# A routed feed-forward block: 16 one-tile units in a pipeline in place of 8 rounds of two tiles

## The chip, the cores and the metric

The kernel runs on one core of a Trainium2 chip, as one program. The metric is the time of one execution on the device, in microseconds (us). Times are the median of several executions; one further execution was profiled.

## The reference, cut to what matters

The input x is 128 x 128 x 256. A gated linear attention over the first 128 tokens and a cross-attention come first; both kernels compute them with the same code. The change is in the last part, a feed-forward block on routed tokens (mixture of depths): of each of the 128 rows of the batch, 15 tokens are picked by a router, and only these pass through a small attention and a two-layer network.

```python
weights = (x @ router_w)[..., 0] + router_b[0]
topv, topi = jax.lax.top_k(weights, k)          # k = 16
sel_idx = jnp.sort(topi[:, :kc], axis=1)         # kc = 15
x_sel = x[bidx, sel_idx]; w_sel = weights[bidx, sel_idx]
hn = rmsnorm(x_sel, ln1)
q = rope(heads(hn @ wq), pos_sel); kk = rope(heads(hn @ wk), pos_sel); v = heads(hn @ wv)
sc = jnp.einsum('bhqd,bhkd->bhqk', q, kk) / np.sqrt(hd) + m_sel[:, None]
o = jnp.einsum('bhqk,bhkd->bhqd', jax.nn.softmax(sc, -1), v).transpose(0, 2, 1, 3).reshape(b, kc, d) @ wo
x1 = x_sel + o
x2 = x1 + jax.nn.gelu(rmsnorm(x1, ln2) @ w1) @ w2
return out_with(x2 * w_sel) + x * (1.0 - sel_mask)   # scattered back; the result is added to x
```

There are 16 heads of 16 columns; the network is 1024 wide.

## The kernel before, in words

Everything that changes is in `tail_phase`. A tile is 8 batch rows with 16 slots each, 128 rows of 256 columns; there are 16 tiles. All data is in 32-bit floats. Each engine has its own list of instructions, in the order in which the code writes them, and engines wait for each other by counting semaphores (`done`, `used`). There is no planner.

First DVE forms the router's weights, finds the largest 16 per batch row (L1383 to L1390) and turns them into row numbers (L1396). SP stores the indices to memory (L1249) behind the loads of mask, norms and all six weights (L1242 to L1247), and loads them back broadcast, one tile at a time (L1229). POOL gathers the picked rows by indirect DMA: two tiles into `first` (L1265), and, after two stores of x_out have freed the space, 14 into `later` (L1269).

Then eight rounds of two tiles follow (`turns`, L1197): round 0 written out, rounds 1 to 6 as a loop (`Fori`, L1200), round 7 written out. Each step in a round is written as `for w in range(W2)`, so both tiles pass it before the next step. The steps of a round are: projections of q, k, v (PE, L1571), rotation by sine and cosine tables (DVE, L1458 to L1464), transposes (PE, L1556), copies out of the accumulators (ACT L1340, DVE L1470), scores as 64 small 32x32 matmuls per tile (PE, L1589), mask, maximum, subtraction (DVE, L1478 to L1483), exponential (ACT, L1346), transpose and sum (DVE, L1488, L1489), the weighing of the values as 64 small matmuls (PE, L1603), division (DVE, L1496), transpose, output projection (PE, L1612), residual and sum of squares (DVE, L1500, L1503), the power -1/2 (POOL, L1278), scaling by the norm (DVE, L1507), transpose, widening to 1024 (PE, L1621), GELU (ACT, L1358), narrowing (PE, L1629), residual and blend (DVE, L1514, L1518), scatter (POOL, L1292). In between stand steps of the next round: its masks (PE L1544 and L1551, ACT L1317, DVE L1444), its first norm (DVE L1427 to L1437, POOL L1276, L1278), and the scaling of the rows that are not picked (ACT, L1328), which SP stores as x_out (L1235).

Of the kernel before, what the change touches and what calls it, by code (L numbers as in the profile page):

```python
# [14 lines left out]
P = 128  # L15
# [1070 lines left out]
def tail_weights(nc, ctx, hbm, tiles):  # L1086
# [3 lines left out]
        "outside": [P, 32], "odd_scale": [P, 2], "mhalf": [P, 2]}  # L1090
# [13 lines left out]
def tail_phase(nc, hbm, rows, W, x_rows, ln3_dot, ident, row_dma, row_count, x_store, x_out):  # L1104
# [5 lines left out]
    W2 = 2  # L1110
    with ExitStack() as ctx:
        sb = lambda name, shape, dt=F32: ctx.enter_context(nc.sbuf_tensor(name, shape, dt))
        sem = lambda name: ctx.enter_context(nc.semaphore(name))
        router, router_b, iota_p, own_turn, tile_of, row_base, inv_freq, outside, odd_scale, mhalf = (
            W[n] for n in "router router_b iota_p own_turn tile_of row_base inv_freq outside odd_scale mhalf".split())
# [10 lines left out]
        ln = sb("f_ln", [P, 2, D])  # L1126
        mask = sb("f_mask", [P, 4, P])
# [9 lines left out]
        now_row = sb("f_now_row", [P, W2], U32)  # L1137
# [6 lines left out]
        sin_cos = sb("r_sin_cos", [P, 2, tiles, HD // 2])  # L1144

        first = sb("f_first", [P, W2, ROW_W])
        later = x_rows[:, 0:tiles - W2, :]
        idx_b = sb("f_idx_b", [P, W2, P])
        sel = sb("f_sel", [P, W2, P])
        wts = sb("f_wts", [P, W2, HEADS, 32])  # L1150
        hidden = sb("f_hidden", [P, W2, FC, P])
        xo = sb("f_xo", [P, W2, D])
        xs = sb("f_xs", [P, W2, D])
        hn = sb("f_hn", [P, W2, D])
        hT = sb("f_hT", [P, W2, DC, P])
        vt = sb("f_vt", [P, W2, D])
        qk = sb("f_qk", [P, W2, 2 * D])
        qz = sb("f_qz", [P, W2, 2, DC, P])
        kT = sb("f_kT", [P, W2, DC, P])
        m1 = sb("f_m1", [P, W2, P])  # L1160
        mk = sb("f_mk", [P, W2, 32])
        ss = sb("f_ss", [P, W2, 2])
        rs = sb("f_rs", [P, W2, 2])
        mx = sb("f_mx", [P, W2, HEADS])
        den = sb("f_den", [P, W2, HEADS])
        ps = ctx.enter_context(nc.psum_tensor("f_ps", [P, W2, 4, 512], F32))
# [10 lines left out]
        gathered = [sem("r_gathered_a"), sem("r_gathered_b")]  # L1177
        ang_done = sem("r_ang_done")
        sin_done = sem("r_sin_done")

        mask_dma = sem("f_mask_dma")
        ln_dma = sem("f_ln_dma")
        late_dma = sem("f_late_dma")
        names = ("sel_v m1_ps m1_a xs_v base_v ss_v rs_v rs_p hn_v msk_ps mk_v z_a hT_ps hT_a qk_ps v_ps rot_v "
                 "sub_v rope_v vt_a qkT_ps qz_a kT_v sc_ps add_v mx_v sc_v ex_a den_v pt_v inv_v pv_ps o_v oT_ps oT_a "
                 "wo_ps x1_v ss2_v rs2_v rs2_p hn2_v h2T_ps h2T_a w1_ps ge_a w2_ps xo_v proc_v now_p").split()
        S = {n: sem("f_" + n) for n in names}
        pool_tally = sem("f_pool_tally")
        pe_tally = sem("f_pe_tally")
        idx_dma = [sem("f_idx_dma0"), sem("f_idx_dma1")]  # L1190
        base_dma = [sem("f_base_dma0"), sem("f_base_dma1")]
# [3 lines left out]
        ROUNDS = tiles // W2  # L1195

        def turns(body, eng):  # L1197

            body(0, False)
            with eng.Fori(1, ROUNDS - 1) as i:  # L1200
                body(i, False)
            body(ROUNDS - 1, True)

        def done(eng, name, i, w):

            eng.wait_ge(S[name], i * W2 + w + 1)

        def used(eng, name, i, w):

            need(eng, S[name], (i - 1) * W2 + w + 1)  # L1210

        def bank(w, b, lo=0, hi=512):
            return ps[:, w, b, lo:hi]

        def flat(t, w):
            return t[:, w].rearrange("p c s -> p (c s)")

        def slot_rows(i, w):

            if isinstance(i, int) and i == 0:  # L1220
                return first[:, w]
            return later[:, bass.ds((i - 1) * W2 + w, 1), :].rearrange("p a d -> p (a d)")

        @block.sync
        def _(sp):
            def slots_of(i):
                for w in range(W2):
                    used(sp, "sel_v", i, w)
                    sp.dma_start(idx_b[:, w, :], scratch_idx[bass.ds((i * W2 + w) * P, P)].partition_broadcast(P)).then_inc(idx_dma[w], 16)  # L1229

            def kept(i):
                for w in range(W2):
                    done(sp, "z_a", i, w)
                    first_row = (i * W2 + w) * ROWS_PER_TILE
                    sp.dma_start(x_out.rearrange("b t d -> t b d")[:, bass.ds(first_row, ROWS_PER_TILE), :],  # L1235
                                 x_all[:, bass.ds(first_row, ROWS_PER_TILE), :]).then_inc(base_dma[w], 16)

            def body(i, last):
                if not last:
                    slots_of(i + 1)  # L1240
                    kept(i + 1)
            sp.dma_start(mask[:], hbm["ffn_mask"]).then_inc(mask_dma, 16)  # L1242
            for k in range(2):
                sp.dma_start(ln[:, k, :], hbm[f"L0_ffn_ln{k + 1}"].partition_broadcast(P)).then_inc(ln_dma, 16)
            loads = ((w_q, "L0_ffn_wq"), (w_k, "L0_ffn_wk"), (w_v, "L0_ffn_wv"), (w_o, "ffn_wo_by_head"), (w_1, "L0_ffn_w1"), (w_2, "L0_ffn_w2"))
            for dst, name in loads:
                sp.dma_start(dst[:], hbm[name].rearrange("(c p) n -> p c n", p=P)).then_inc(late_dma, 16)  # L1247
            sp.wait_ge(top_done, 1)
            sp.dma_start(scratch_idx.rearrange("(b r) -> b r", r=SLOTS), picked[:, 0]).then_inc(scratch_out, 16)  # L1249
            sp.wait_ge(scratch_out, 16)  # L1250
            slots_of(0)
            kept(0)
            turns(body, sp)
            for w in range(W2):
                sp.wait_ge(base_dma[w], 16 * ROUNDS)
                sp.wait_ge(out_dma[w], 16 * ROUNDS)

        @block.gpsimd
        def _(eng):
# [4 lines left out]
            for w in range(W2):  # L1264
                eng.indirect_dma_start(first[:, w], None, x_store, bass.IndirectOffsetOnAxis(ap=row_of[:, 0, w:w + 1], axis=0)).then_inc(gathered[0], 16)  # L1265
            for w in range(W2):
                eng.wait_ge(base_dma[w], 16)
            for i in range(W2, tiles):
                eng.indirect_dma_start(later[:, i - W2], None, x_store, bass.IndirectOffsetOnAxis(ap=row_of[:, 0, i:i + 1], axis=0)).then_inc(gathered[1], 16)  # L1269

            def rms(i, k, squares, mean, scale, scale_used):
                for w in range(W2):
                    done(eng, squares, i, w)
                    used(eng, scale_used, i, w)
                    settle(eng, pool_tally)
                    eng.tensor_scalar(rs[:, w, k:k + 1], ss[:, w, k:k + 1], 1.0 / D, RMS_EPS, ALU.mult, ALU.add).then_inc(S[mean], 1)  # L1276
                    done(eng, mean, i, w)
# [445 lines left out]
```

## Time and profile before

| | |
|---|---|
| median of 3 runs (lowest, highest) | 1839.43 us (1838.29, 1840.61) |
| the profiled execution | 1838.03 us, span 1836.2 us |
| busy share of the span | PE 87%, PEld 71%, DVE 77%, ACT 64%, POOL 48% |
| mean granted clock of TensorE | 0.927 of full speed |
| feed-forward block | from about 1418 us to the end |

PE is the matmul engine, PEld its weight loads, which overlap the matmuls. In the trace a 32-bit matmul of the program shows as two records, a transpose as one. The shares are means over three phases; what the change is worth is read from the last one. "issue" as a cause means that the engine waited for nothing that the profile shows.

### The profile page before, as it was taken

How to read it: one execution, taken by the hardware profiler on the slowest of the kernel's cores; microseconds unless marked ns; L12 is line 12 of the kernel's file. 1: busy time of each engine (PE TensorE's matmuls, PEld its weight loads, DVE VectorE, ACT ScalarE, POOL GpSimd, SP SyncE). 2: the span in 40 equal slices, each digit the busy share in tenths (PEclk: the TensorE clock that was granted, in tenths of full speed). 3: DMA queues.
4: the chain of work that ended last, by engine and by line, in shares of the span. 5: the costliest groups of instructions: out<-in, count | busy, mean ns of one | idle time of the engine just before them, and what ended most of it. 6: DMA issues, size and time to landing. Idle time of an engine off the chain costs nothing. (4 is left out here: it accounts for less than half of the span.)

```text
span 1836.2 us, 74236 instructions
## 1 busy us (share of the span) xinstructions
PE 1601.5 (87%) x27857; PEld 1307.8 (71%) x27857; DVE 1411.3 (77%) x2952; ACT 1173.6 (64%) x2598; POOL 878.6 (48%) x1846
## 2 busy tenths in 40 slices
PE   6999999978999999999999999999995277888886
PEld 5888888856777777777777777777774166777775
DVE  5999999955889999999999999999997144444443
ACT  4666666636877777777777777777774243444442
POOL 4666666624555555555555555555553301111110
PEclk9999999978999999999999999999997577877787
DMA  5530000000111111111111111111111501111110
GB/s 152 157 104 0 0 0 0 0 12 19 31 36 35 35 35 35 35 35 35 35 35 35 35 35 35 35 35 35 35 33 38 170 29 53 54 65 66 57 56 7
DMA packets 73118, 79.24 MB, mean 43 GB/s; under 512 B 8097, under 2 KB 63458, under 8 KB 73058
## 3 DMA queue, kind: packets, MB, share of 16 engines
q1 hardware_dynamic: 71522, 74.31, 13.2%
q0 software_dynamic: 1536, 4.10, 0.7%
q8 instruction: 42, 0.69, 0.2%
q14 instruction: 18, 0.15, 0.0%
HBM read 42.60 MB, written 35.92 MB: 43 GB/s over the span
## 5 line engine op out<-in xcount | busy, mean ns | idle before, releaser
L853 DVE TENSOR_REDUCE a_nmax<-a_psM 128x8 bf16<-128x1024 f32 x256 | 311.3, 1216 | 73.6 <-PE a_psM L989 73.5
L782 ACT ACTIVATE a_pT<-a_psE 128x1024 f32<-128x1024 f32 x256 | 248.1, 1021 | 44.0 <-PE a_psE L1017 37.9
L792 ACT ACTIVATE a_parts<-a_psO,a_half_rows 128x256 f32<-128x256 f32 x512 | 200.9, 475 | 79.6 <-PE a_psO L1029 79.6
L860 DVE RECIPROCAL a_rden<-a_parts 128x256 f32<-128x256 f32 x128 | 222.7, 1740 | 6.2 <-POOL a_parts L695 6.1
L684 POOL TENSOR_SCALAR a_qz_bf<-a_qz 128x1024 bf16<-128x1024 f32 x64 | 67.9, 1060 | 238.2 <-ACT a_qz L752 217.1
L695 POOL TENSOR_TENSOR a_parts<-a_parts 128x512 f32<-128x512 f32 x128 | 162.6, 1271 | 28.9 <-ACT a_parts L792 28.9
L340 DVE TENSOR_TENSOR g_X<-g_X,g_fac 128x256 f32<-128x256 f32 (+1 forms) x384 | 153.6, 400 | 0.8
L1011 PE MATMUL a_psE<-a_qz,a_kT 32*128 32x256 f32 x2048 | 148.6, 403 | 3.6
L974 PE MATMUL a_psE<-a_w_v,a_cT 128*128 128x256 f32 x512 | 128.7, 394 | 25.9 <-ACT a_pT L782 25.9
L709 POOL TENSOR_TENSOR a_prod<-x_rows,a_router 128x512 f32<-128x512 f32 x64 | 81.5, 1273 | 143.0 <-DVE x_rows L875 143.0
L1039 PE MATMUL a_psE<-a_w_o,a_oT 128*128 128x256 f32 x512 | 141.3, 399 | 7.2 <-DVE x_rows L875 5.1
L989 PE MATMUL a_psM<-a_k_bf,a_qz_bf 32*128 32x128 bf16 x2048 | 101.4, 217 | 47.9 <-POOL a_k_bf L678 25.4
L1029 PE MATMUL a_psO<-a_pT,a_v 128*32 128x128 f32 x4096 | 140.1, 278 | 0.0
L1029 PEld LDWEIGHTS a_psO<-a_pT,a_v 128*32 128x32 f32 x4096 | 105.2, 110 | 42.7 <-issue 42.6
L752 ACT ACTIVATE a_qz<-a_psA,a_qb_cols,a_odd_scale 128x256 f32<-128x256 f32 x256 | 123.7, 563 | 18.1 <-PE a_psA L957 18.1
L957 PE MATMUL a_psA<-a_hT,a_w_q 128*128 128x256 f32 x512 | 130.4, 398 | 0.7 <-ACT a_hT L744 0.7
L974 PEld LDWEIGHTS a_psE<-a_w_v,a_cT 128*128 128x128 f32 x512 | 92.5, 190 | 47.1 <-ACT a_pT L782 36.9
L989 PEld LDWEIGHTS a_psM<-a_k_bf,a_qz_bf 32*128 32x128 bf16 x2048 | 61.0, 93 | 88.8 <-issue 53.7
L966 PE MATMUL a_psE<-a_cT,a_w_k 128*128 128x256 f32 x512 | 121.0, 379 | 0.0
L427 PE MATMUL g_psP<-g_hT,g_w_qkg 128*64 128x128 f32 x1536 | 111.2, 281 | 4.2 <-DMA g_level_mask<-in_level_mask 1.8
L1011 PEld LDWEIGHTS a_psE<-a_qz,a_kT 32*128 32x128 f32 x2048 | 96.7, 186 | 24.6 <-issue 23.0
L869 DVE TENSOR_TENSOR a_oT<-a_parts,a_rden 128x256 f32<-128x256 f32 x128 | 102.3, 799 | 13.2
(190 smaller groups left out, 3730.5 us busy)
## 6 DMA issues: line engine op xcount, KB each, us to landing
x_store<-x_rows SPq DMA_DIRECT2D x64, 260.0 KB, 2.8
x_rows<-in_x SPq DMA_DIRECT2D x64, 256.0 KB, 2.8
a_cT<-in_ctx_turned SPq DMA_DIRECT2D x64, 256.0 KB, 2.7
out_x<-x_rows SPq DMA_DIRECT2D x16, 1024.0 KB, 4.5
f_w<-in_L_ffn_w SPq DMA_DIRECT2D x2, 1024.0 KB, 9.1
f_idx_b<-scratch_idx SPq DMA_DIRECT2D x16, 64.0 KB, 4.9
a_w_q<-in_L_xattn_Wq SPq DMA_DIRECT2D x1, 256.0 KB, 3.5
a_w_k<-in_L_xattn_Wk SPq DMA_DIRECT2D x1, 256.0 KB, 3.9
```

The lines of the kernel that those rows point to most:

```text
L340: eng.tensor_tensor(o, a, f, ALU.mult).then_inc(level_done if k < 5 else X_done, 1)
L695: eng.tensor_tensor(parts[:, 0], parts[:, 0], parts[:, 1], ALU.add).then_inc(joined, 1)
L782: eng.activation(pT[:, r, 2 * pair:2 * pair + 2], psE[:, 2 * pair:2 * pair + 2].rearrange("p q (k t) -> p q k t", k=4), ACT.Exp).then_inc( ...
L792: last = eng.activation(parts[:, odd, what], psO[:, odd * 2 * P:(odd + 1) * 2 * P], ACT.Copy, scale=half_rows[:, half:half + 1])
L853: eng.tensor_reduce(out, psM[:].rearrange("p q (k s) -> p q k s", k=4), AX.X, ALU.max, negate=True).then_inc(nmax_done, 1)
L860: eng.reciprocal(rden[:], parts[:, 0, 1]).then_inc(rden_done, 1)
L957: last = eng.matmul(psA[:, m * 2 * P:(m + 1) * 2 * P], w_q[:, ch, m * P:(m + 1) * P], hT[:, ch], start=ch == 0, stop=ch == DC - 1)
L974: last = eng.matmul(psV[:, r * D:(r + 1) * D], cT[:, parity, ch, r, :], w_v[:, ch, :], start=ch == 0, stop=ch == DC - 1)
L989: last = eng.matmul(psM[:, b, k * P:(k + 1) * P], qz_bf[rows, parity, odd, ch, r, :], k_bf[rows, parity, ch, r, :], start=True, stop=True)
L1011: eng.matmul(psE[:, q, ch * 2 * P:(ch + 1) * 2 * P], kT[rows, parity, ch, r, :], qz[rows, parity, :, ch, r, :], start=ch == 0, stop=False, ...
L1029: last = eng.matmul(psO[32 * q:32 * q + 32, (2 * odd + ch) * P:(2 * odd + ch + 1) * P], v1[:, parity, r, 8 * ch + 2 * q + odd, :], pT[:, r ...
L1039: last = eng.matmul(psC[:, 0:D], oT[:, r, ch, :], w_o[:, ch, :], start=ch == 0, stop=ch == DC - 1)
```

## The change

The rounds become 16 units of one tile. Each engine runs bodies i from -2 to 16, all written out, with no loop; a body holds early steps of unit i + 2, middle steps of unit i + 1 and i, and late steps of unit i - 1. The accumulators become six separate tensors (`psA` to `psE`) that the steps share. The masks of all 16 units are formed ahead of the bodies, in four groups of four tiles. The first norm no longer scales the rows: its weights `ln1` are multiplied into w_q, w_k and w_v by POOL, and its factor per row goes into the sine and cosine tables and into the copy of the values; `ln2` goes into w_1. The first gathers are four tiles in place of two. Scaling and storing of unpicked rows are split into groups of 2, 4 and 2 rows.

The diff, cut to the order of the work and the new steps (the removed lines are in the code above; the other step functions hold the same operations as before, for one tile):

```diff
+        def bodies(body):
+
+            for i in range(-LEAD, tiles + DRAIN):
+                body(i, lambda k: 0 <= i + k < tiles)
...
+            for dst, name in ((w_q, "L0_ffn_wq"), (w_k, "L0_ffn_wk"), (w_v, "L0_ffn_wv")):
+                sp.dma_start(dst[:], hbm[name].rearrange("(c p) n -> p c n", p=P)).then_inc(qkv_dma, 16)
             sp.wait_ge(top_done, 1)
...
+            sp.dma_start(idx_b[:, 0:CHUNK], scratch_idx[0:CHUNK].partition_broadcast(P)).then_inc(idx_dma[0], 16)
+            sp.dma_start(w_o[:], hbm["ffn_wo_by_head"].rearrange("(c p) n -> p c n", p=P)).then_inc(w_o_dma, 16)
+            sp.dma_start(idx_b[:, CHUNK:], scratch_idx[CHUNK:].partition_broadcast(P)).then_inc(idx_dma[1], 16)
+            sp.dma_start(w_1[:], hbm["L0_ffn_w1"].rearrange("(c p) n -> p c n", p=P)).then_inc(w_1_dma, 16)
+            sp.dma_start(w_2[:], hbm["L0_ffn_w2"].rearrange("(c p) n -> p c n", p=P)).then_inc(w_2_dma, 16)
+            for u in range(tiles):
...
+            def body(i, on):
+                if on(0):
+                    second_factor(i)
+                if on(-1):
+                    scatter(i - 1)
+            for u in range(FIRST):
+                gather(u)
+            eng.wait_ge(qkv_dma, 48)
+            for wt_ in (w_q, w_k, w_v):
+                for ch in range(DC):
+                    last = eng.tensor_scalar(wt_[:, ch], wt_[:, ch], ln_cols[:, 0, ch:ch + 1], None, ALU.mult)
+            last.then_inc(qkv_p, 1)
+            first_factor(0, 0, FIRST)
+            eng.wait_ge(w_1_dma, 16)
+            for ch in range(DC):
+                last = eng.tensor_scalar(w_1[:, ch], w_1[:, ch], ln_cols[:, 1, ch:ch + 1], None, ALU.mult)
+            last.then_inc(w_1_p, 1)
+            eng.wait_ge(base_dma[0], 16)
+            eng.wait_ge(base_dma[1], 16)
+            for u in range(FIRST, tiles):
+                gather(u)
+            first_factor(1, FIRST, tiles)
+            bodies(body)
...
+            def values(u):
...
+                eng.activation(vt[:, u % 2], psC[:, 0:D], ACT.Copy, scale=rs1[:, u:u + 1]).then_inc(S["vt_a"], 1)
...
+            def body(i, on):
+                if on(0):
+                    outputs_turned(i)
+                if on(1) and i >= 1:
+                    kept(i + 1, 0, 2)
+                if on(2):
+                    rows_turned(i + 2)
+                if on(1):
+                    queries(i + 1)
+                    if i >= 1:
+                        kept(i + 1, 2, 6)
+                if on(0):
+                    second_turned(i)
+                if on(1):
+                    exponent(i + 1)
+                if on(0):
+                    gelu(i, 0)
+                    gelu(i, 1)
+                if on(2):
+                    values(i + 2)
...
+            def scale_tables(part, lo, hi):
...
+                eng.wait_ge(sin_done, part + 1)
+                eng.wait_ge(rs1_done, part + 1)
+                shape = [P, 2, hi - lo, HD // 2]
+                eng.tensor_tensor(sin_cos[:, :, lo:hi], sin_cos[:, :, lo:hi], rs1[:, lo:hi].unsqueeze(1).unsqueeze(3).broadcast_to(shape), ALU.mult).then_inc(scaled_v, 1)
...
+            def attended(u):
...
+                eng.tensor_tensor(x1[:], psA[:, 0:D], xs[:, u % 4], ALU.add).then_inc(S["x1_v"], 1)
+                done(eng, "x1_v", u)
+                used(eng, "rs2_p", u)
+                done(eng, "rope_v", min(u + 1, tiles - 1))
+                eng.tensor_tensor_reduce(junk, x1[:], x1[:], 1.0, 0.0, ALU.mult, ALU.add, ss[:, u % 2:u % 2 + 1]).then_inc(S["ss_v"], 1)
...
+            def body(i, on):
+                if on(2):
+                    centred(i + 2)
+                if i == -2:
+                    scale_tables(0, 0, FIRST)
+                if on(0):
+                    masked(i)
+                if on(-1):
+                    second_norm(i - 1)
+                if on(0):
+                    maxima(i)
+                    lowered(i)
+                if on(1):
+                    rotated(i + 1)
+                if on(0):
+                    weights_turned(i)
+                    normalised(i)
+                    unselected(i)
+                if on(1):
+                    keys(i + 1)
+                if on(-1):
+                    fed(i - 1)
+                if on(0):
+                    attended(i)
+                if on(-1):
+                    processed(i - 1)
+                if i == 0:
+                    eng.wait_ge(gathered[2], 16 * 4)
+                    eng.wait_ge(gathered[3], 16 * 8)
+                    angles(1, FIRST, tiles, later)
+                if i == 2:
+                    scale_tables(1, FIRST, tiles)
+            eng.wait_ge(gathered[0], 32)
+            eng.wait_ge(gathered[1], 32)
+            angles(0, 0, FIRST, first)
             select(0)
-            layer_norm(0)
-            eng.wait_ge(ln_dma, 32)
-            first_norm(0)
-            turns(body, eng)
+            select(1)
+            masks(0)
+            select(2)
+            masks(1)
...
+            masks(2)
+            masks(3)
...
+            def body(i, on):
+                if on(2):
+                    turn_rows(i + 2)
+                if on(1):
+                    turn_keys(i + 1)
+                if on(0):
+                    turn_outputs(i)
+                if on(-1):
+                    narrow(i - 1)
+                if on(1):
+                    turn_queries(i + 1)
+                if on(0):
+                    project_out(i)
+                if on(1):
+                    scores(i + 1)
+                if on(2):
+                    project(i + 2)
+                if on(0):
+                    turn_second(i)
+                if on(2):
+                    values(i + 2)
+                if on(0):
+                    widen(i)
+                if on(1):
+                    weigh(i + 1)
...
+            mask_rows(0)
+            mask_rows(1)
             mask_columns(0)
-            turn_rows(0)
-            eng.wait_ge(late_dma, 96)
-            turns(body, eng)
+            mask_rows(2)
+            mask_columns(1)
+            mask_rows(3)
```

The first place is PE's queue in the steady part: one loop round from the weighing on, before (x128 and x64 are matmuls of two tiles and of one; `f_ps` is the one accumulator tensor),

```order
L1603 MATMUL f_ps<-f_vt,f_wts 32x16 x128
L1556 MATMUL f_ps<-ident,f_qz 128x128 x4
L1612 MATMUL f_ps<-f_w_o,f_hT 128x256 x4
L1556 MATMUL f_ps<-ident,f_hn 128x128 x4
L1621 MATMUL f_ps<-f_hT,f_w 128x128 x32
L1551 MATMUL f_ps<-f_sel,f_m 32x32 x8
L1629 MATMUL f_ps<-f_w,f_hidden 128x256 x16
L1556 MATMUL f_ps<-ident,f_hn 128x128 x4
L1200 REGISTER_ALU
L1200 COMPARE_AND_BRANCH
```

and, of the same engine, one body of the change, from the weighing to the next one (`f_xs` rows, `f_qk` keys or queries, `f_o` outputs, `f_h` second norm, `f_work` GELU results or softmax weights):

```order
L1705 MATMUL f_psA<-f_vt,f_work 32x16 x64
L1647 MATMUL f_psC<-ident,f_xs 128x128 x2
L1647 MATMUL f_psB<-ident,f_qk 128x128 x2
L1647 MATMUL f_psD<-ident,f_o 128x128 x2
L1746 MATMUL f_psE<-f_w,f_work 128x256 x8
L1647 MATMUL f_psD<-ident,f_qk 128x128 x2
L1719 MATMUL f_psA<-f_w_o,f_oT 128x256 x2
L1692 MATMUL f_psE<-f_kT,f_qz 32x32 x64
L1662 MATMUL f_psB<-f_w_q,f_hT 128x256 x2
L1662 MATMUL f_psB<-f_w_k,f_hT 128x256 x2
L1647 MATMUL f_psD<-ident,f_h 128x128 x2
L1667 MATMUL f_psC<-f_w_v,f_hT 128x256 x2
L1735 MATMUL f_psE<-f_h2T,f_w 128x128 x16
```

Between the output projection (L1719) and the second norm's transpose (`f_h`, L1647) there now stand the scores of the next unit and the projections of the one after it; before, the transposes (L1556) follow the output projection (L1612) directly.

The second place is POOL's queue at the start, before (`f_rs` is the first norm's factor),

```order
L1265 DMA f_first<-x_store,r_row_of 128x260 x2
L1269 DMA x_rows<-x_store,r_row_of 128x260 x14
L1276 TENSOR_SCALAR f_rs<-f_ss 128x1
L1278 TENSOR_TENSOR f_rs<-f_rs,t_mhalf 128x1
L1276 TENSOR_SCALAR f_rs<-f_ss 128x1
```

and now:

```order
L1277 DMA f_first<-x_store,r_row_of 128x260 x4
L1310 TENSOR_SCALAR f_w_q<-f_w_q,t_ln_cols 128x256 x2
L1310 TENSOR_SCALAR f_w_k<-f_w_k,t_ln_cols 128x256 x2
L1310 TENSOR_SCALAR f_w_v<-f_w_v,t_ln_cols 128x256 x2
L1282 TENSOR_SCALAR r_square<-r_square 128x4
L1284 TENSOR_TENSOR r_rs<-r_square,t_mhalves 128x4
L1315 TENSOR_SCALAR f_w<-f_w,t_ln_cols 128x1024 x2
L1277 DMA x_rows<-x_store,r_row_of 128x260 x12
L1282 TENSOR_SCALAR r_square<-r_square 128x12
L1284 TENSOR_TENSOR r_rs<-r_square,t_mhalves 128x12
```

The factor (`r_rs`) of the first four tiles now stands ahead of the other gathers, and the scalings of w_q, w_k, w_v and w_1 (`f_w`) stand there too.

## Rows read from the trace of the kernel before

**Rows 1.** Stretches: one loop round, the last round. Columns: stretch, length, busy PE..POOL (x), clock, DMA.

```profile
1653.50:1697.81 44.31, 37.36 (x681) 31.91 (x681) 20.52 (x50) 18.87 (x37) 5.58 (x12) 0.77 0.17 56
...
1785.75:1836.20 50.45, 34.27 (x657) 29.66 (x656) 16.94 (x37) 10.24 (x17) 5.18 (x10) 0.81 0.05 17
```

**Rows 2.** Chain of waits in that loop round: start, us, what.

```profile
1672.24 3.66 PE f_ps L1612 x8
...
1676.78 0.04 issue
...
1678.19 0.65 POOL f_rs L1278
```

**Rows 3.** Timeline of PE in that round: start, us, line, out<-in, xcount, idle before.

```profile
1654.44 1.03 PE L1571 MATMUL f_ps<-f_w_k,f_hT 128*128 128x256 f32 x4
1655.31 1.03 PE L1571 MATMUL f_ps<-f_w_v,f_hT 128*128 128x256 f32 x4
...
1658.76 0.60 PE L1556 MATMUL f_ps<-ident,f_qk 128*128 128x128 f32 x4
...
1661.12 2.55 PE L1589 MATMUL f_ps<-f_kT,f_qz 32*32 32x32 f32 x256
...
1667.40 3.61 PE L1603 MATMUL f_ps<-f_vt,f_wts 32*32 32x16 f32 x256 [1.30 <-DVE f_wts L1488]
...
1679.95 9.23 PE L1621 MATMUL f_ps<-f_hT,f_w 128*128 128x128 f32 x64
...
1689.38 7.17 PE L1629 MATMUL f_ps<-f_w,f_hidden 128*128 128x256 f32 x32
```

**Rows 4.** Stretches by granted clock, PE alone: stretch, length, PE busy, clock, DMA.

```profile
1643.01:1663.49 20.48, 18.73 (x358) 1.00 0.28 96
1663.49:1683.97 20.48, 15.34 (x313) 0.50 0.00 0
```

**Rows 5.** Timeline of PE in the round ahead of the loop.

```profile
1481.16 1.27 PE L1589 MATMUL f_ps<-f_kT,f_qz 32*32 32x32 f32 x87 [1.88 <-issue]
...
1489.39 1.47 PE L1603 MATMUL f_ps<-f_vt,f_wts 32*32 32x16 f32 x93 [1.63 <-issue]
```

**Rows 6.** DMA queues, 1476 to 1492, then 1609.36 to 1653.5: packets, MB, share.

```profile
q8 instruction: 4, 0.07, 1.8%
...
q1 hardware_dynamic: 2353, 2.21, 14.9%
```

**Rows 7.** Waits, loop's first pass, then last round: us, times, longest.

```profile
PE f_ps L1603 <- issue: 3.3, 2, 1.7
...
PE f_ps L1589 <- issue: 2.5, 1, 2.5
...
PE f_ps L1589 <- issue: 2.0, 1, 2.0
...
PE f_ps L1603 <- issue: 1.0, 1, 1.0
```

**Rows 8.** Start: timeline of POOL and DVE; one row of the chain of waits.

```profile
1427.87 1.21 POOL L1265 DMA_INDIRECT f_first<-x_store,r_row_of  x1 [8.87 <-DVE r_row_of L1396]
...
1435.01 0.18 DVE L1405 TENSOR_TENSOR r_ang<-f_first,t_inv_freq 128x16 f32<-128x16 f32 x1 [8.03 <-DMA f_first<-x_store,r_row_of]
...
1445.80 0.95 POOL L1269 DMA_INDIRECT x_rows<-x_store,r_row_of  x1 [0.30 <-issue]
...
1436.11 7.65 DMA out_x<-x_rows
```

**Rows 9.** Timeline of PE: the first projection.

```profile
1465.39 2.05 PE L1571 MATMUL f_ps<-f_w_q,f_hT 128*128 128x256 f32 x4 [0.29 <-DVE f_mk L1444]
```

**Rows 10.** Groups by line and form, the loop round: busy us, mean ns, idle before.

```profile
L1481 DVE TENSOR_REDUCE f_mx<-f_qk 128x16 f32<-128x512 f32 x2 | 1.4, 688 | 0.1
...
L1346 ACT ACT_TABLE_LOAD x1 | 1.3, 1283 | 0.0
```

**Rows 11.** Chain of waits at the end.

```profile
1823.06 6.92 PE f_ps L1629 x32
```

More of the change, by code:

```diff
@@ L1231, in kept @@
[L1231 to L1241, printed above, removed]
@@ L1258, in _ @@
+            for u in range(tiles):
+                sp.wait_ge(base_dma[u], 16)
+            for w in range(2):
+                sp.wait_ge(out_dma[w], 16 * (tiles // 2))
         @block.gpsimd
@@ L1263, in _ @@
             eng.wait_ge(row_of_done, 1)
[L1264 to L1277, printed above, removed]
-                    eng.tensor_tensor(rs[:, w, k:k + 1], rs[:, w, k:k + 1], mhalf[:, 0:1], ALU.pow).then_inc(S[scale], 1)
@@ L1370, in _ @@
+            kept(0, 0, ROWS_PER_TILE)
+            kept(1, 0, ROWS_PER_TILE)
+            table(0, 0, FIRST)
+            for c in range(4):
+                mask_copy(c)
+            bodies(body)
         @block.vector
         def _(eng):
-            tile = lambda i, w: i * W2 + w
             c = Chain(eng, route_v, 0)
@@ new lines, in turned, with turn_rows, project @@
+                    last = eng.transpose(out[:, ch * P:(ch + 1) * P], src[:, ch * P:(ch + 1) * P], ident[:])
+                return last
+            def turn_rows(u):
+                done(eng, "xs_v", u)
+                need(eng, S["vt_a"], u)
+                turned(psC, xs[:, u % 4]).then_inc(S["hT_ps"], 1)
+            def project(u):
+                done(eng, "hT_a", u)
+                need(eng, S["kT_v"], u)
+                if u == 0:
+                    eng.wait_ge(qkv_p, 1)
+                for wt_, lo in ((w_q, 0), (w_k, D)):
+                    for ch in range(DC):
+                        last = eng.matmul(psB[:, lo:lo + D], hT[:, ch, :], wt_[:, ch, :], start=ch == 0, stop=ch == DC - 1)
+                last.then_inc(S["qk_ps"], 1)
@@ new lines, in values, with turn_keys, turn_queries @@
+            def values(u):
+                for ch in range(DC):
+                    last = eng.matmul(psC[:, 0:D], hT[:, ch, :], w_v[:, ch, :], start=ch == 0, stop=ch == DC - 1)
+                last.then_inc(S["v_ps"], 1)
+            def turn_keys(u):
+                done(eng, "rope_v", u)
+                turned(psB, qk[:, D:2 * D]).then_inc(S["tk_ps"], 1)
+            def turn_queries(u):
+                done(eng, "rope_v", u)
+                need(eng, S["oT_a"], u)
+                turned(psD, qk[:, 0:D]).then_inc(S["tq_ps"], 1)
@@ new lines, in turn_outputs, with project_out @@
+            def turn_outputs(u):
+                done(eng, "o_v", u)
+                need(eng, S["h2T_a"], u)
+                turned(psD, o[:]).then_inc(S["oT_ps"], 1)
+            def project_out(u):
+                done(eng, "oT_a", u)
+                if u == 0:
+                    eng.wait_ge(w_o_dma, 16)
+                for ch in range(DC):
+                    last = eng.matmul(psA[:, 0:D], oT[:, ch, :], w_o[:, ch, :], start=ch == 0, stop=ch == DC - 1)
+                last.then_inc(S["wo_ps"], 1)
```

646 lines of the change are left out of this document (303 added, 343 removed).

## The prediction

> **What bounds the kernel now.** I read the stretches first [rows 1]. The first projection of the feed-forward starts at 1465.39 [rows 9], and eight rounds of two tiles follow; one in the loop takes 44.3 us, the last, with what comes after it, 50.5. In the loop round PE is busy 37.4 us, DVE 20.5, ACT 18.9, POOL 5.6. So PE is nearest to a bound, and two things hold it back: it idles 7 us, and its clock is 0.77 in the mean. The chain of waits [rows 2] says where it idles: after the output projection the chain leaves PE for DVE and POOL (the power of the second norm) before the next transpose. Each step of a round is done for both tiles before the next step, so PE's queue holds nothing else meanwhile.
>
> PE's pieces in one round [rows 3] give the work of a tile at the full clock. Projections start 0.87 us apart, so q, k and v cost 2.6; four transposes take 0.60, so ten (rows, keys, queries, outputs, second norm) cost 1.5; scores 2.55 / 2 = 1.3; weighing 3.61 / 2 = 1.8; narrowing (w_2) 7.17 / 2 = 3.6. The output projection took 3.66 for two tiles [rows 2], but at the low clock; it has the shape of one projection, so 0.9. Widening (w_1) took 9.23, of which the 4.0 us until 1683.97 ran at the low clock [rows 4]: 9.23 - 2.0 for two, 3.6 for one. Sum: 15.3 us of PE per tile, against the (1829.98 - 1465.39) / 16 = 22.8 us that a tile takes now [rows 9, 11].
>
> **The clock.** The granted clock is 1.00 for 20.5 us (the rest of widening, narrowing, the next projections, scores), then 0.50 for 20.5 us (weighing, output projection, second norm) [rows 4]. Just before it fell PE had run transposes and 32x32 matmuls [rows 3]; it rose 4 us into widening. The low level costs a round 2.0 on widening, 1.9 on the output projection and about 1.5 on eight transposes: 5.4 us, 2.7 per tile.
>
> **First-run code.** The round ahead of the loop is straight-line code. In it PE stops in the middle of the scores for 1.88 us and in the middle of the weighing for 1.63, with "issue" as the cause [rows 5]; these pieces go at 1.27 / 87 = 15 ns per matmul. In those 16 us an instruction queue moves 4 packets, 0.07 MB; for a round inside the loop no such queue is listed [rows 6], and PE has no such stop. The loop's first pass lost 2.5 + 3.3 us so, the last round, written out again, 2.0 + 1.0 [rows 7]. That is 12.3 us for six tiles: 2.1 per tile of code that runs for the first time. The change writes all 16 units out, so each unit is such code.
>
> **The change, part by part.**
>
> *Start.* Now PE's first projection waits behind POOL, where 14 gathers, 1.25 us each, queue behind a store of x_out that lands at 1443.8, and the first norm's factor behind the gathers [rows 8]. After the change the factor goes into the sine tables and the values' rows, so transposes and projections need only gathered rows. The new chain: POOL starts at 1427.87, four gathers are issued by 1432.6; rows now land 4.7 us after the second issue (1430.3 to 1435.01); with fewer weight bytes ahead I take 4, 1436.5. Twelve small DVE steps at 0.21 (0.18 in [rows 8] and a gap): 1439. Then DVE forms all masks ahead of unit 0: a selection 0.7; four mask-row matmuls of 512 columns at the low clock, each like the first projection's four passes of 256 [rows 9], 2.0; four groups of 16 column matmuls, 0.6 each; copies and hops 1.4: 12.5, so 1451.5. Centring, transposes, copy: 2. The first projection starts at **1453.5** (1449 if half of the mask rows run at the full clock, 1458 if copies and columns overlap with nothing). Gain 12.
>
> What else moves there is covered. On SP only w_q, w_k and w_v stay ahead of the indices' store; w_o, w_1 and w_2 go behind it and ahead of the stores of x_out. From 1427 on SP's queue holds 3.5 MB of loads and 2 MB of stores, at the 0.3 MB per us of today's start (estimate: a 1 MB store took 7.65 us beside another [rows 8]) 18 us: gathers 4 to 15 wait for the stores until about 1446, are issued by 1461 and land by 1464. DVE waits for them at the end of its body 0, near 1479: 15 us of cover; were it gone, each us late would cost one. POOL's six scalings of w_q, w_k, w_v have from 1432.6 to 1453, the two of w_1 until widening near 1483; they stand ahead of the gathers, whose stores land no earlier.
>
> *A full body.* PE 15.3, and twelve changes of piece at 0.05 (hops in the chain are about 0.04 [rows 2]): 15.9. First-run code 2.1. The clock: the stretches without wide matmuls become shorter (weighing, a stop and three transposes 4.6 us; scores and a stop 3.2), but come twice per tile, so I take three quarters of today's loss, 2.0, with 0 and 2.7 as ends. **Body: 20.0 us** (18.0 to 20.7).
>
> Does anything else bind? From scores to weighing: mask, maximum, subtraction, transpose 0.69 each for 512 columns [rows 10], so about 0.42 for the 256 of the second norm, and 2.2 for the rotation (two passes over 512, two over 256; the exponential runs beside it), hops: 5.9. Behind it PE has projection 1.7, transposes 0.3, values 0.9, widening 3.6: 6.5. Covered by 0.6; a stop on PE lengthens the cover. Output projection to second transpose: two steps on DVE 0.9, the mean and the power on POOL 0.9 [rows 2], one step on DVE 0.4, hops: 2.5, behind scores and projection, 3.0. DVE has 10 us of work in 20. ACT loads its tables for exponential and GELU once per tile (1.28 each [rows 10]) and splits GELU: 9.4 + 1.5 = 11 of 20. The masks leave the bodies (0.9 of PE per tile), and so do the first norm and the row-number copies; SP stores the same 16 MB and loads indices twice, not 16 times; POOL scatters after each unit as before. All of this I cost at nothing: the cover is PE's 20 us.
>
> *Fill and drain.* Bodies -2 to 0 hold three tiles' projections, two scores and weighings, one output projection, one widening, 18 transposes: 21 us at the full clock; 6 for the low clock of the start, 4 for first-run code, 2 for changes of piece, 7 of serial waits (rotation 2.2, query copies 0.9, softmax 2.7 beyond the next projection, normalising and copy 1.2): 40. Body 14 has no projection ahead: 17.1. Body 15 has nothing behind its second norm: 12.5. Body 16: half a GELU and narrowing, 3.9. From narrowing's end to the span's end 6.2 as now (1829.98 to 1836.2 [rows 11]).
>
> **Sum:** 1453.5 + 40 + 13 x 20.0 + 17.1 + 12.5 + 3.9 + 6.2 = 1793.2. The profiled execution lasts 1.8 us longer than its span (1838.03 against 1836.2): **1795 us**. The median of the three runs shown lies 1.4 us above that execution. About 0.2% (3.7 us) can be told from no change.
>
> **The rivals.**
>
> A. *First-run code costs nothing*: PE is fed from ahead, no stops, and half of the clock's losses go with them. Body 16.9, fill 6 less: 1795 - 15.5 x 3.1 - 6 = **1741**. For it: not every packet stops PE (four in [rows 6], two stops in [rows 5]). Against: all three stretches of such code [rows 5, 7]. Chance 0.10. The Trainium skill, Runtime: NRT & Kernel Launch, section Instruction fetch mechanics, states this rule: the sequencer streams a long program by itself in 16 KiB blocks, crossing a block is mostly hidden, and kernels prefer full unrolling. The trace agrees on the block (0.07 MB in 4 packets), not on the hiding (1.88 us).
>
> B. *The chain from scores to weighing becomes the bound*, its cover being 0.6: a late table load or a DVE step queued at the wrong place puts 1.5 us into each body: 1795 + 15.5 x 1.5 = **1818**. Against: DVE and ACT idle half the time. Chance 0.10.
>
> C. *The clock stays low*, since in every unit 32x32 matmuls, transposes and stops part the wide pieces. Wide work and transposes (12.2 of the 15.3) double: body 30, fill 12 longer: 1795 + 15.5 x 10 + 12 = **1962**, slower. For it: today 0.50 holds for 20 us of each round. Against: it rose in widening, and each unit has that and narrowing. It decides from a body of 22.8 on, that is where (22.8 - 18.0) / 12.2 = 39% of that work runs low; today 22% does. Chance 0.06.
>
> **The numbers.** The forecast has 0.74. The range goes from a body of 18.0 (1764, less 2 for the start) over one of 20.7 (1806) on to B with a late start and some: 1762 to 1830; outside lie A, C and a little of the forecast. Faster: forecast, A, B, less the forecast's worst end, 0.93; within 0.2%: 0.02; slower: 0.05, nearly all of C.
>
> **What would show it.** PE's first projection near 1453; 20 us from one widening to the next; 15 to 25 stops of 1 to 2.6 us in scores or weighing under "issue", and instruction packets all along; a clock that dips about weighing and returns in narrowing or widening, 0.8 to 0.95 in the mean; PE waiting for DVE and ACT under 1 us per body. Wrong would be a body under 17.5 (A), PE waiting in each body for the transposed weights or the second norm (B), or 0.5 through widening and narrowing (C).

## The result, and the profile after

The changed kernel takes **1729.31 us** (median of 5 runs, 1725.69 to 1744.78) where the kernel before, beside it, takes 1838.4: a ratio of 0.9415, 95% interval 0.9394 to 0.9436. It is faster, as forecast, but 66 us below the forecast of 1795 and outside its range (1762 to 1830); rival A's 1741 is nearest. The first profiled execution is the slowest of its runs (1744.78, span 1743.0), so a second one of the same file (span 1727.69, time 1729.57, run e5 below) stands beside it. In it the stretches are as follows; they go from the routing to the first projection, through the fill (bodies -2 to 0), bodies 1 to 13, body 14, and the rest. Columns: stretch, length, busy PE, PEld, DVE, ACT, POOL (x instructions), clock, DMA share, GB/s.

```profile
1419.82:1455.00 35.18, 11.32 (x151) 6.35 (x151) 11.52 (x43) 12.28 (x23) 23.42 (x21) 0.60 0.74 233
...
1455.00:1485.35 30.35, 23.91 (x601) 19.88 (x601) 18.90 (x46) 9.60 (x18) 7.99 (x9) 0.89 0.11 29
1485.35:1689.27 203.92, 195.25 (x4291) 171.72 (x4290) 114.92 (x260) 137.53 (x248) 27.24 (x39) 0.97 0.21 73
1689.27:1703.20 13.93, 12.10 (x324) 10.45 (x316) 6.68 (x15) 10.27 (x19) 2.01 (x3) 1.00 0.26 86
1703.20:1727.69 24.49, 15.31 (x80) 13.21 (x72) 3.76 (x10) 2.45 (x5) 2.99 (x4) 0.79 0.16 54
```

Thirteen bodies take 204 us, 15.7 each; the forecast had 260. Body i holds the scores of tile i + 1. The loop round of two tiles [rows 1] took 44.31 at a clock of 0.77, with PE idle for 7 us. Now PE is busy 96% of the time at 0.97. In the slower first execution, single bodies from scores to scores:

```profile
1529.72:1544.35 14.63, 14.57 (x330) 12.92 (x330) 8.79 (x21) 10.54 (x20) 2.14 (x3) 1.00 0.24 82
1544.35:1562.93 18.58, 16.44 (x330) 14.15 (x330) 8.97 (x21) 10.53 (x20) 2.03 (x3) 0.91 0.19 66
```

There are two kinds of body. The first kind, 14.63 us, is PE's own work with nothing added; this is its PE timeline (start, us, line, out<-in, xcount):

```profile
1529.72 1.29 PE L1692 MATMUL f_psE<-f_kT,f_qz 32*32 32x32 f32 x128
1530.94 1.13 PE L1662 MATMUL f_psB<-f_w_q,f_hT 128*128 128x256 f32 x4
1531.90 1.03 PE L1662 MATMUL f_psB<-f_w_k,f_hT 128*128 128x256 f32 x4
1532.77 0.38 PE L1647 MATMUL f_psD<-ident,f_h 128*128 128x128 f32 x2
1532.99 1.03 PE L1667 MATMUL f_psC<-f_w_v,f_hT 128*128 128x256 f32 x4
1533.85 3.73 PE L1735 MATMUL f_psE<-f_h2T,f_w 128*128 128x128 f32 x32
1537.52 1.26 PE L1705 MATMUL f_psA<-f_vt,f_work 32*32 32x16 f32 x128
1538.73 0.41 PE L1647 MATMUL f_psC<-ident,f_xs 128*128 128x128 f32 x2
1538.98 0.38 PE L1647 MATMUL f_psB<-ident,f_qk 128*128 128x128 f32 x2
1539.31 0.44 PE L1647 MATMUL f_psD<-ident,f_o 128*128 128x128 f32 x2
1539.59 3.62 PE L1746 MATMUL f_psE<-f_w,f_work 128*128 128x256 f32 x16
1543.04 0.38 PE L1647 MATMUL f_psD<-ident,f_qk 128*128 128x128 f32 x2
1543.26 1.03 PE L1719 MATMUL f_psA<-f_w_o,f_oT 128*128 128x256 f32 x4
1544.35 0.23 PE L1692 MATMUL f_psE<-f_kT,f_qz 32*32 32x32 f32 x4
```

Each piece starts as the one before it ends, and PE is idle for 0.06 us in all. Ahead of the scores its weight loads wait 0.46 us for the queries (see the next rows), nearly all of it beside matmuls that still run. The weighing, x256 and 3.61 for two tiles in [rows 3], is 1.26 for one. The second kind (18.58) has a stop, here in the scores. On the weight loads' timeline of the first execution (the cause of the idle time in brackets):

```profile
1544.35 1.03 PEld L1692 LDWEIGHTS f_psE<-f_kT,f_qz 32*32 32x32 f32 x111 [0.46 <-ACT f_qz L1362]
1547.57 0.23 PEld L1692 LDWEIGHTS f_psE<-f_kT,f_qz 32*32 32x32 f32 x17 [2.19 <-issue]
```

This answers to [rows 5], but only one body in three has it, and only in the scores or right behind them: in tile 8 the stop lies within the query projection that follows, in both traces. This is the row of the first:

```profile
1595.55 1.07 PE L1662 MATMUL f_psB<-f_w_q,f_hT 128*128 128x256 f32 x3 [1.65 <-issue]
```

### The profile page after: what moved, and what is told of

Same layout as the page of the kernel before. It is cut to its first block and busy times, and to the rows that moved or that the text cites. A ratio compares the mean times of both kernels' runs of the same rounds, so it can differ in the third digit from the quotient of the medians.

```text
span 1743.0 us, 73682 instructions
## 1 busy us (share of the span) xinstructions
PE 1569.7 (90%) x27833; PEld 1278.7 (73%) x27833; DVE 1394.2 (80%) x2886; ACT 1191.6 (68%) x2617; POOL 879.3 (50%) x1810
```

## The experiments

The order below is by question. The theory: code that runs for the first time stops PE in a dense run of 32x32 matmuls, and the clock falls behind a wait of some length. The rivals stand in each expectation.

**Where the stops come from: e5, e7, e2, e1b.** e5 is the changed kernel unedited.

> The changed kernel once more, nothing edited, for a second trace and more times: its profiled execution was 15 us above its median. All theories: median 1726 to 1733. Theory of first-run code: the stops in the scores come at the same instructions of TensorE's program as in the first trace (tiles 5, 8, 10, 13 and 15), whatever the time they are reached.

Measured: 1731.2 (ratio 0.9401, 0.9376 to 0.9426). Here the stops are in tiles 5, 8, 10 and 13, at the same instruction as in the first trace: behind 111 loads of the scores in tile 5, behind 100 and 119 in tiles 10 and 13, and behind the first product of the query projection in tile 8. Those in tiles 2 and 15 of the first trace (2.22 and 1.25 us) were missing, so not every stop recurs.

```profile
1534.86 1.03 PEld L1692 LDWEIGHTS f_psE<-f_kT,f_qz 32*32 32x32 f32 x111 [0.46 <-ACT f_qz L1362]
1538.08 0.23 PEld L1692 LDWEIGHTS f_psE<-f_kT,f_qz 32*32 32x32 f32 x17 [2.19 <-issue]
```

e7 puts 22 more small matmuls ahead of the first body:

```
-                        last = eng.matmul(psE[32 * q:32 * q + 32, c, i * 32:(i + 1) * 32], ...
+                        for n in range(1 if c < 3 else 3 if 4 * i + q < 6 else 2):
+                            last = eng.matmul(psE[32 * q:32 * q + 32, c, i * 32:(i + 1) * 32], ...
```

> 22 products of the last mask (128x32) are issued a second or third time ahead of the first body, 0.5 us of work; all that follows in TensorE's program stands 44 loads and products (22 of each) further on. In the changed kernel the stops came 91 to 130 loads and products behind the start of a tile's scores, at tiles 2, 5, 8, 10, 13 and 15, and that place moves on by 49 (of 128) from tile to tile. Theory of first-run code: the place is set by where an instruction stands in the program, so it is 44 less here and comes into the range 91 to 130 at other tiles: stops at tiles 3, 6, 11 and 14 (1 and 9 may stop too), none at 2, 5, 8, 10, 13 and 15; time 1723 to 1735, as many stops as before. Rival (data, semaphores or transfers set it): the stops stay at tiles 5, 8, 10, 13 and 15.

Measured: 1730.4 (0.9396, 0.9369 to 0.9424). The stops came in tiles 3, 6, 11 and 14, with shorter ones (1.04 and 0.86) in 1 and, just behind the scores, in 9, and none in 2, 5, 8, 10, 13 or 15. Tiles 6 and 11, and tile 5, now without a stop, on the weight loads' timeline of e7:

```profile
1538.26 1.17 PEld L1693 LDWEIGHTS f_psE<-f_kT,f_qz 32*32 32x32 f32 x128 [0.47 <-ACT f_qz L1362]
...
1552.90 1.07 PEld L1693 LDWEIGHTS f_psE<-f_kT,f_qz 32*32 32x32 f32 x116 [0.47 <-ACT f_qz L1362]
1555.86 0.20 PEld L1693 LDWEIGHTS f_psE<-f_kT,f_qz 32*32 32x32 f32 x12 [1.89 <-issue]
...
1630.46 0.97 PEld L1693 LDWEIGHTS f_psE<-f_kT,f_qz 32*32 32x32 f32 x105 [0.47 <-ACT f_qz L1362]
1633.39 0.28 PEld L1693 LDWEIGHTS f_psE<-f_kT,f_qz 32*32 32x32 f32 x23 [1.95 <-issue]
```

116 and 105 are the places that the expectation gives. By its step of 49 (of 128), the place 111 of tile 5 becomes 32 in tile 6, and the 100 of tile 10 becomes 21 in tile 11; 44 loads less (each of the 22 products shows as two loads and two products), and one period of 128 more, is 116 and 105 (32 + 128 - 44 and 21 + 128 - 44). The place in the program sets the stop; data, semaphores and transfers are the same in both kernels.

e2 makes the dense run twice as long (`for n in range(8): q = n % 4` in the scores, in place of `for q in range(4)`).

> The 64 score products of each tile are issued twice, to the same output: 64 more 32x32 products per body, 1.2 us at the full clock, 19 us for 16 tiles. Theory of first-run code: the dense stretch is now twice as long as before, so each body has a stop in it (1.25 to 2.5 us and 1.7 us of low clock behind it) where one of three had: 19 + 10 more stops of 3.9 us = 58 us, 1787, up to 1830 if some bodies have two. Rival (fetching keeps up except by chance): the 19 us alone, 1748.

Measured: 1816.06 (0.9876, 0.9834 to 0.9917), 85 us more than e5 for 19 us of matmuls. The waits of the weight loads in 14 bodies (us in total, times, longest), and the stretch:

```profile
PEld f_psE L1693 <- issue: 37.5, 18, 2.5
```

```profile
1477.29:1772.43 295.14, 257.73 (x6412) 223.38 (x6411) 127.69 (x292) 144.50 (x261) 29.58 (x43) 0.84 0.16 55
```

One of the 18 is a wait of 0.65 us ahead of tile 1's scores; the other 17 are stops in the scores of 14 bodies, 2.2 us each. A body takes 21.1 where 14.63 + 1.2 would be 15.8. Of the 5.3 between, 2.6 is stops, the rest goes with the clock (0.84). The places tell more, here of tiles 5, 6 and 7:

```profile
1560.39 1.54 PEld L1693 LDWEIGHTS f_psE<-f_kT,f_qz 32*32 32x32 f32 x128 [2.19 <-issue]
...
1579.04 1.44 PEld L1693 LDWEIGHTS f_psE<-f_kT,f_qz 32*32 32x32 f32 x160 [0.46 <-ACT f_qz L1362]
1582.47 0.91 PEld L1693 LDWEIGHTS f_psE<-f_kT,f_qz 32*32 32x32 f32 x96 [1.99 <-issue]
1598.52 1.84 PEld L1693 LDWEIGHTS f_psE<-f_kT,f_qz 32*32 32x32 f32 x209 [0.47 <-ACT f_qz L1362]
1602.50 0.65 PEld L1693 LDWEIGHTS f_psE<-f_kT,f_qz 32*32 32x32 f32 x47 [2.14 <-issue]
```

The stops lie behind 111, 160 and 209 loads, again 49 apart. In the unedited kernel, whose run ends at 128, the same places fall behind 111, 32 and 81 loads, and only the first stopped. So a place early in a dense run passes, and the next one, 128 loads further on, stops if the run is still going. That is how two tiles' scores stood in the straight rounds of the kernel before [rows 5], from which the forecast took its price. It is not the whole rule: by the same count (an estimate, with 46 loads between scores and weighing) places some 90 to 120 loads into the weighing come in tiles 3, 6, 11 and 14 of the changed kernel, and the weighing, just as dense, stopped nowhere. What sets it apart was not tested.

e1b writes PE's bodies 2 to 13 as a loop of two bodies. DVE makes the copy of the rows for it, and the rows have three buffers in place of four to make room:

```
-            bodies(body)
+            for i in range(-LEAD, 2):
+                body(i, lambda k: 0 <= i + k < tiles)
+            with eng.Fori(1, tiles // 2 - 1) as turn:
+                for odd in range(2):
+                    body(At(turn * 2 + odd, odd), lambda k: True)
+            for i in range(tiles - 2, tiles + DRAIN):
+                body(i, lambda k: 0 <= i + k < tiles)
```

> Only TensorE's program is written as a loop: bodies 2 to 13 become six turns of two bodies, so that from body 4 on no instruction of TensorE runs for the first time. VectorE writes a second copy of the centred rows (128x256, some 0.4 us per body, off TensorE's path). Theory of first-run code (a stop in the scores in one body of three, some 2.1 us long, with about 1.7 us at the low clock behind it, 3.9 us in all): four of the changed kernel's stops lie in bodies 4 to 13 (at 1545.38, 1593.60, 1626.18, 1674.46), so 15 to 16 us go away, less 0 to 1 us for each of six jumps: 1713 to 1721, no wait under issue in the scores and a granted clock of 1.00 from body 4 to 13, every body 14.6 us. Rival (the stops come from data or from the transfers and not from the code): the stops stay, 1729 to 1736.

Measured: 1724.51 (0.9382, 0.9357 to 0.9408); the interval overlaps e5's, the traces show the difference. Eight bodies of e1b, then the same eight of e5 (scores of tile 6 to those of 14):

```profile
1550.76:1669.56 118.80, 116.18 (x2640) 103.72 (x2641) 72.35 (x169) 84.37 (x153) 16.26 (x24) 1.00 0.23 79
```

```profile
1551.76:1680.29 128.53, 122.24 (x2641) 107.08 (x2641) 70.84 (x161) 84.32 (x153) 16.91 (x24) 0.96 0.22 76
```

No stop in the loop, and a clock of 1.00 for 208 us on end. From 1490 to 1680 the instruction queue moved this in e1b, and this in e5 (packets, MB, share):

```profile
q8 instruction: 7, 0.11, 0.3%
```

```profile
q8 instruction: 31, 0.51, 1.1%
```

Behind the loop, where the code is straight again, tile 15 has a stop that e5 has not:

```profile
1687.70 0.27 PEld L1721 LDWEIGHTS f_psE<-f_kT,f_qz 32*32 32x32 f32 x22 [2.41 <-issue]
```

Of the 15 us expected, e1b's profiled execution gained 9.4 on e5's (span 1718.3), the medians 6.7. A body takes 14.85 in the loop, not 14.63, some 2.6 us in twelve, and the stop in tile 15 took 2.41; the rest of the difference is not broken down.

**What a wait costs: e3, e11.** e3 issues the weighing right behind the scores (and ACT's exponential ahead of its copy of the second norm), so the softmax is waited for in each body; e11 fills that wait with products that nobody reads.

```
-                if on(1):
-                    scores(i + 1)
                 if on(2):
                     project(i + 2)
+                if on(1):
+                    scores(i + 1)
+                    weigh(i + 1)
...
-                if on(1):
-                    weigh(i + 1)
```

> The weighing of a tile is issued right behind its scores (the projections ahead of both), so TensorE waits for the softmax in each body, as it did in each round of the kernel before. From the changed kernel's trace the scores' end lies 5.3 us ahead of the weights (1530.92 to 1536.2), so the wait is 16 x 5.3 = 85 us. Theory that the clock falls behind a wait: the granted clock of a body falls to some 0.77, as in the loop round before, and its 14.1 us of matmuls become up to 18.3: 1830 to 1880. Rival (the clock stays up as the engine is busy for two thirds of the time): 1814.

> The run e3 (weighing right behind the scores, so that TensorE waits 5.1 us for the softmax in each body) with 20 products of the identity with itself (128x128, output unused) in that wait, some 4.3 us of work at the full clock, so that the engine works on through it. The wait is as long as in e3; only the clock can change. Theory that a wait of this length costs its own time and then the low clock behind it (10.24 us of each 23.9 us body of e3): the clock stays at 1.00 and a body takes 14.6 + 5.1 + 0.6 = 20.3 us in place of 23.9: 1847 less 13 to 15 bodies of 3.6 us = 1793 to 1803. Rival (the matmuls were slower in e3 for another reason, as their order): 1840 to 1850.

In e11, `spin(20)`, 20 products of the identity with itself, stands between `scores` and `weigh`. Measured: e3 1847.13 (1.0038, 1.0021 to 1.0054), so the whole gain is gone; e11 1807.71 (0.9819, 0.9798 to 0.984), 5 us above its expected range. One body of e3, then one of e11, weighing to weighing:

```profile
1607.04:1630.90 23.86, 17.65 (x330) 15.71 (x330) 8.88 (x21) 10.54 (x19) 2.03 (x3) 0.79 0.15 52
```

```profile
1614.94:1635.98 21.04, 19.49 (x370) 17.70 (x370) 8.88 (x21) 10.53 (x19) 2.03 (x3) 1.00 0.16 57
```

With 40 more instructions on PE the body is 2.8 us shorter: in e11 the clock was 1.00 from 1461 to 1796. In e3 it was 0.50 for 10.24 us of each body, from some 1.1 us into the wait to 6.4 us behind it. These are two pieces of e3's body with their waits; the second, for ACT's copy of the values, had not been expected and is in e11 too:

```profile
1607.04 1.90 PE L1705 MATMUL f_psA<-f_vt,f_work 32*32 32x16 f32 x128 [4.99 <-DVE f_work L1533]
...
1617.06 0.41 PE L1647 MATMUL f_psC<-ident,f_xs 128*128 128x128 f32 x2 [1.14 <-ACT f_vt L1356]
```

14.63 plus these two waits is 20.76; the other 3.1 us of e3's 23.86 then go to the low clock. So of e3's loss against the changed kernel about 39 us (1847.13 - 1807.71) is the clock, the rest the waiting itself.

**The start: e4, e8, e12.** In e4 DVE selects for the masks before it waits for gathered rows, and ACT copies masks ahead of the sine table.

```
-            eng.wait_ge(gathered[0], 32)
-            eng.wait_ge(gathered[1], 32)
-            angles(0, 0, FIRST, first)
             select(0)
             select(1)
-            masks(0)
             select(2)
+            masks(0)
+            select(3)
+            centred(0)
+            eng.wait_ge(gathered[1], 32)
+            angles(0, 0, FIRST, first)
```

> Only the start is changed: VectorE selects for the masks ahead of the wait for the gathered rows, the centring of the first tile comes ahead of the rotation angles, and ScalarE copies the masks ahead of the sine table. Theory that the masks' chain (14.5 us, 1442.4 to 1457) behind the gathers sets the first projection: the chain starts at about 1434.5 when the indices have landed, the first transposes come at some 1447 in place of 1457.35, and 8 to 11 us go away: 1718 to 1721. Rival (the scaled weights, or the rows of the later tiles, which the storing of the rows holds back, are late next): a wait in body 1 or 2 takes it back, 1727 to 1730.

Measured: 1727.55 (0.9377, 0.9341 to 0.9413), not to be told from e5, though 1718 to 1721 was expected. The first projection came at 1447.52, 7.5 us earlier than in e5, but from it to the scores of tile 2 it took 40.02 at a clock of 0.72, where e5 took 35.94 at 0.91:

```profile
1447.52:1487.54 40.02, 36.57 (x628) 28.50 (x628) 20.89 (x52) 13.49 (x26) 18.08 (x18) 0.72 0.15 42
```

> The start of the run e4 (masks ahead of the gathered rows), and besides products of the identity with itself (128x128, output unused): 18 between the routing and the masks, where TensorE waits 7 us for the indices, and 4 behind each of the four mask products, where it waits for ScalarE's copy. They lie in waits and keep the engine working. Theory that the 7.5 us which e4 gained ahead of the first projection were given back by the clock (TensorE ran at 0.50 for 17 us between first projection and scores of tile 2 there, for 7 us in the changed kernel's second trace): the clock is at 1.00 before the first projection and the stretch from it to the scores of tile 2 takes 35 to 36 us in place of 40, the masks' chain itself is up to 3 us shorter: 1716 to 1722. Rival (something other than the clock took it back, as transfers): 1726 to 1730 as e4.

Measured: 1723.37 (0.9375, 0.9353 to 0.9396), just above its range; that stretch took 38.51 us at 0.78, and not at 1.00 as expected. e12 adds the loop and products in the first bodies' waits.

> The loop of e1b and the start of e8, with the order of the bodies as in the changed kernel (e9's order did not make a body without a stop shorter: 14.85 us against 14.63), and products of the identity, output unused, in the waits of the first bodies too (3 ahead of the first projection and of the key transposes and scores of tiles 0 and 1, 6 ahead of their weighing). Theory (the gains of the loop and of the start are apart, and the low clock between first projection and the scores of tile 2 comes from the waits there): 1723 (e8) less 7 (loop) less 3 to 5 (that stretch at 1.00 in place of 38.5 us): 1711 to 1714. Rival (the products lie on the path, or the clock falls there all the same): 1716 to 1720, as e10.

Measured: **1717.9** (0.9336, 0.932 to 0.9353), clear of e5's interval: 0.7% below the changed kernel. The clock stayed at 1.00 for 215 us. But 1711 to 1714 had been expected, and the first stretch stayed long at a high clock:

```profile
1447.93:1485.76 37.83, 33.13 (x678) 28.78 (x676) 22.34 (x55) 13.48 (x26) 18.18 (x18) 0.95 0.16 45
```

So the low clock is not all that holds the first bodies; what else does was not settled. The products may lie on the path themselves, as e12's rival has it: PE was busy for 33.1 us in this stretch, 29.4 in e5's.

**The order in the body: e6, e9, e10.** e6 issues the query projection where PE waits for the queries and the key projection between the halves of the scores; e9 also moves DVE's `second_norm(i - 1)` ahead of `masked(i)`.

> The two products of the query projection of the tile after next are issued ahead of the scores, where TensorE waits 0.48 us for the queries in each body, and the two of its key projection between and behind the halves of the scores. Expected from the changed kernel's trace: 14 waits of 0.48 us are filled, 6.7 us; the scores end 0.9 us later, which the 1.25 us between the weights (1536.26) and their use (1537.51) covers; a stop in the scores comes in half as long a run of small products, so some are shorter: 1717 to 1723. Rival (the softmax chain was the bound after all, and the wait moves ahead of the weighing): 1727 to 1732.

> The run e6 (query projection ahead of the scores, key projection between their halves), in which TensorE then waited 1.1 us in each body for the second norm's rows, and VectorE's second norm now ahead of the masking of the scores, which it stood behind. Theory (the order on VectorE alone made that wait): the wait goes, and of the 0.48 us filled per body 0.3 to 0.48 remains: 14 x 0.3 to 0.48 = 4 to 7 us, 1723 to 1727 where the changed kernel has 1729 to 1731. Rival (the factor from GpSimd is what is late): the wait stays, 1733 to 1740.

Measured: e6 1737.2 (0.9437, 0.9414 to 0.9461), a miss, slower than its rival too: a wait for the second norm's rows (`f_h`) came up, in PE's waits of e6:

```profile
PE f_psD L1647 <- DVE f_h L1559: 6.6, 11, 0.7
```

e9, 1724.41 (0.9378, 0.9352 to 0.9405), overlaps e5: that wait is gone, as DVE's order made it. But a body without a stop takes 14.85. There was next to nothing to fill: the 0.48 us of the expectation are the wait of the weight loads, while PE itself was idle for 0.06 of 14.63. What changed is that stops shrank to 0.36 to 0.73 us, now that wide matmuls part the halves of the scores, and the clock stayed at 1.00 for 242 us.

> All of them: TensorE's bodies 2 to 13 as a loop, the start of e8 and the order of e9. If the gains are on the same path and add up: 1731 less 7 (loop, measured), less 8 to 14 (start, if e8 holds), less 4 to 7 (e9, if it holds): 1703 to 1712. If the start gives nothing: 1717 to 1721.

Measured: 1717.88 (0.9341, 0.9328 to 0.9354). The gains did not add up. Loop and order remove the same stops, which would explain it; e12, without that order, has the same time.

## Why the prediction was wrong

Right were the direction and its mechanism: PE is the bound, and the pipeline hides the waits for DVE, POOL and ACT. Scores to weighing, rival B's chain, is covered (no wait ahead of the weighing in a full body). By the forecast's own sign, a body under 17.5, the outcome is rival A's. Against the second trace, span 1727.69, the terms of the sum went thus:

| term | forecast | measured | difference |
|---|---|---|---|
| first projection | 1453.5 | 1455.0 | +1.5 |
| fill | 40 | 30.35 | -9.65 |
| 13 full bodies | 260 | 203.92 | -56.1 |
| body 14 | 17.1 | 13.93 | -3.2 |
| bodies 15, 16, end | 22.6 | 24.49 | +1.9 |

**The step that failed is "a full body", 20.0 us, and in it three terms.**

*First-run code, 2.1, and the clock, 2.0.* Together they cost (203.92 - 13 x 14.63) / 13 = 1.06. PE's waits under "issue" in the 13 bodies of the second trace:

```profile
PE f_psE L1692 <- issue: 6.2, 3, 2.4
PE f_psB L1662 <- issue: 1.6, 1, 1.6
```

So stops cost 0.60 per body, and the clock with all else 0.46. The 2.1 was measured on rounds where the dense pieces of two tiles stand back to back; the forecast carried it over per tile of code. e2 puts such a run back and gets 17 stops in 14 bodies; in the changed kernel each dense run has wide pieces ahead of it, four of 13 runs of scores have a stop in them or right behind, and no weighing has. Rival A was nearer to this than the forecast, and I gave it 0.10. Its rule (the Trainium skill, Runtime: NRT & Kernel Launch, Instruction fetch mechanics: crossing a block is mostly hidden) is borne out: 31 packets, four stops in e5 between 1490 and 1680. The same section's reason for unrolling, that a taken branch to code outside the fetched part forces a fetch, did not show in this loop: e1b moved 7 packets and its loop had no stop. Whether the loop's start counted as outside no run shows.

*The clock* was thought to fall with the stretches of transposes and 32x32 matmuls. It does not: in e1b and e9 they run in each body at 1.00 for over 200 us. It fell with waits: 3.41 us at 0.50 behind most stops of about 2 us, 10.24 from within the 5 us waits of e3 on, none when e11 filled them. The waits of 0.46 of the weight loads in each body left it at 1.00. A stop alone made a body 16.90 (tile 5 in e5, with no fall), one with a fall 18.2 to 18.9; the same stop of 2.19 us in tile 5 was followed by a fall in the first trace and by none in e5, and what decided that is open. In the round of [rows 3], too, PE had waited just ahead of the scores behind which the clock fell, which the forecast's reading left out:

```profile
1660.53 0.66 PE L1556 MATMUL f_ps<-ident,f_qk 128*128 128x128 f32 x4 [1.17 <-DVE f_qk L1464]
```

*The work, 15.9.* It is 14.63: the weighing was sized at 1.8 from a row that lies in the stretch at 0.50 [rows 3, 4] and is 1.26 at most. The 0.6 for changes of piece is not there as such: from start to start the rows above make up the 14.63, with PE idle for 0.06.

*The fill* was forecast too long: no stop came in it (4 us forecast), and where 21 us of work and 6 for the clock had been added, PE was busy for 23.9 at a clock of 0.89 in the second trace, and for 28.5 at 0.72 in the first, whose fill took 32.19. *The start* was off by little: 1455.0 and 1458.51 in the two traces, where its bounds were 1449 and 1458.

## What to carry to other kernels

A price read from the trace belongs to the surroundings it was read in: before moving "2 us per tile" to new code, ask what stood ahead of the stop, and whether it still stands there. Look for what a wait on TensorE costs beside its length: here waits of 2 to 5 us mostly brought the low clock with them, and nearly 40 us of what one wait per body cost came from the clock, so a pipeline that removes such waits earns twice. An idle time of the weight loads is not one of PE; read PE's own busy time before filling it. Size a piece only from rows at one known clock.

## What had not been expected

The place of a stop could be foretold to the instruction (e7: 116 and 105 loads, by the rule set down beforehand). Work that nobody reads made a kernel faster: 20 products per body, 2.8 us less (e11). And 7.5 us won ahead of the first projection did not show in the time (e4), since the next stretch became 4 us longer, at a clock of 0.72 in place of 0.91, and the rest was within what the runs scatter by.
